# A small GpSimd instruction behind every row gather of a graph network's two edge layers

## What was changed

Behind each gather of a table supertile's block GpSimd runs one more instruction, and waits for its end before it goes on. In the first edge layer it is a memset of a spare tile of 128 x 128. In the last it is the compare of one block of the destinations of the table supertile eight back, work that VectorE did before for a whole supertile at once; for the first eight table supertiles it is the memset. To have the destinations in time, gathers are asked for eight supertiles further ahead in program order, and the destinations of the last eight supertiles are made behind all gathers.

```diff
+    pause = sb(life, "pause", [P, 128])
...
                 for j in range(SUP):
                     r_tok_[g] = r_in[b].by(pool.indirect_dma_start(
                         rows[b][:, j, :], None, t1_dram, bass.IndirectOffsetOnAxis(ap=idxA[:, k * SUP + j:k * SUP + j + 1], axis=0)), 16)
+                    link(pool, pool.memset(pause[:, :], 0.0))
...
-            RG, RT, MC = 6, 12, 2 * F + 1
+            RG, RT, MC, DST_BACK = 6, 12, 2 * F + 1, 8
...
                 for j in range(SUP):
                     rt_tok[g] = r_in[b].by(pool.indirect_dma_start(
                         table_rows[b][:, j, 0:RC], None, t3_dram, bass.IndirectOffsetOnAxis(ap=idxA[:, k * SUP + j:k * SUP + j + 1], axis=0)), 16)
+                    if g < DST_BACK:
+                        link(pool, pool.memset(pause[:, :], 0.0))
+                    else:
+                        make_dst_part(g - DST_BACK, j)
+
+            def make_dst_part(g, j):
+                col = GK[g] * SUP + j
+                dstg_tok[g] = c_dstg.by(pool.tensor_scalar(dstG[g % 4][:, j, :], iota128[:, 0:WIN], dloc[:, col:col + 1], None, ALU.is_equal))
+                pool.wait_ge(*dstg_tok[g])
+
+            def last_dst(g):
+                pool.wait_ge(*a_tok[GK[g - 4]])
+                for j in range(SUP):
+                    make_dst_part(g, j)
...
+            def ask_ahead(i, asked):
+                made = [g + DST_BACK + 1 for z in range(max(i - 1, 0)) for g in after[z]]
+                upto = max([g + 1 for g in after[i]] + made + [asked])
+                for g in range(asked, min(upto, len(GK))):
+                    fetch_table_rows(g)
+                return min(upto, len(GK))
...
                 if i < n:
-                    for g in after[i]:
-                        fetch_table_rows(g)
+                    asked = ask_ahead(i, asked)
...
                     for g in after[i - 2]:
-                        dstg_tok[g] = make_dst(dstG[g % 4], GK[g], a_tok[GK[g - 4]] if g >= 4 else None)
                         rows_tok[g] = weigh_rows(g)
...
                     for g in after[i - 2]:
                         k = GK[g]
+                        if g >= len(GK) - DST_BACK:
+                            last_dst(g)
                         add_up(k, dstG[g % 4], table_rows[g % RT], MC, rows_tok[g], dstg_tok[g])
                         put_sums(k)
```

More of the change, by code:

```diff
@@ L2111, in relation_layer @@
             c_xt, c_w = (Counted(nc, f"pe_{x}") for x in ("turned", "expanded"))
-            c_xkept = Counted(nc, "act_turned")
+            c_xkept, c_dstg = Counted(nc, "act_turned"), Counted(nc, "pool_table_dsts")
             keys_tok, hot_tok, ty_tok, gat, selt, fold_tok, G_tok, w_tok, prod_tok, e_tok, msg_tok, a_tok, sum_tok = ({} for _ in range(13))
@@ L2338, in put_sums @@
                 o_out[h].by(act.dma_start(m3_dram[bass.ds(base, WIN), h, :], sums[h][at, :]), 16)
+            def ask_ahead(i, asked):
[4 more added lines that the diff above has]
+                return min(upto, len(GK))
+            asked = 0
             TILES = [0] + [FIRST_TILES + 4 * i for i in range(PLAIN - 1)] + [NT]
```

## The program it belongs to

```python
# L1: 8 edge types
A = edge_emb[edge_type].reshape(-1, 16, 16)
msg = jnp.einsum('emh,eh->em', A, features[edge_src])
m = jax.ops.segment_sum(msg, edge_dst, num_segments=6250)   # then a GRU step
...
# L3: 90 edge types
h_src = h[src]
z_src = h_src @ Ws.T; z_dst = h[dst] @ Ws.T; z_e = he @ Ws.T
e = jnp.concatenate([z_src, z_e, z_dst], axis=1) @ Wa.T
msg = jnp.einsum('ei,eio->eo', h_src, W_rel[rel_type]) * e
h_out = jax.ops.segment_sum(msg, dst, num_segments=n_nodes)
```

## The kernel as it stood

| what | value |
| --- | --- |
| time, median of 3 | 3860.91 us (3850.5 to 3862.48) |
| profiled execution: its own time / span | 3863.14 us / 3859.2 us |
| TensorE (PE) busy | 3445.1 us, 89% |
| VectorE (DVE) busy | 2701.0 us, 70% |
| GpSimd (POOL) busy | 2038.2 us, 53% |
| ScalarE (ACT) busy | 1302.3 us, 34% |
| granted TensorE clock, mean | 0.94 |

### Profiler output for the unedited kernel

The page is one execution under the profiler, slowest core; times in us unless marked ns, Lnnn a source line. Parts: engine busy times, 40 slices in busy tenths (PEclk is TensorE's granted clock), DMA queues, the critical chain, the costliest instruction groups (busy, mean ns, idle before and its releaser), DMA issues. The chain is left out here.

```text
span 3859.2 us, 77557 instructions
## 1 busy us (share of the span) xinstructions
PE 3445.1 (89%) x28548; PEld 2059.7 (53%) x28548; DVE 2701.0 (70%) x6415; ACT 1302.3 (34%) x2874; POOL 2038.2 (53%) x1856
## 2 busy tenths in 40 slices
PE   6878878999999977998898988667899999999996
PEld 4656654554455544554444444334566666666664
DVE  8999993332221137887777777455899999999986
ACT  6899980001100002333333333206322222222221
POOL 1000000883000006888888888516777777777776
PEclk8999998999899979999999999778999999999997
DMA  6444437856163383222222222478422222222221
GB/s 167 64 93 64 93 80 315 325 207 261 42 256 146 146 332 90 61 61 53 56 54 53 57 53 57 122 266 337 142 53 54 51 55 50 55 50 53 53 50 39
DMA packets 471193, 445.60 MB, mean 115 GB/s; under 512 B 357553, under 2 KB 406609, under 8 KB 459675
## 3 DMA queue, kind: packets, MB, share of 16 engines
q1 hardware_dynamic: 389178, 391.82, 32.1%
q0 software_dynamic: 55216, 38.70, 6.0%
q10 hardware_dynamic: 26417, 10.05, 1.0%
HBM read 346.18 MB, written 95.85 MB: 115 GB/s over the span
## 5 line engine op out<-in xcount | busy, mean ns | idle before, releaser
L1814 POOL DMA_INDIRECT rows<-typed_table,ring x640 | 815.9, 1275 | 203.8 <-issue 194.7
L1408 PE MATMUL L_ps<-ring,L_T 128*128 128x448 fp8e4 (+1 forms) x4606 | 675.6, 388 | 37.6 <-DMA ring<-adj 33.7
L2239 PE MATMUL l_ps_g<-ring,h_part 128*128 128x512 f16 x2660 | 639.3, 380 | 6.8 <-DVE ring L2221 6.8
L1408 PEld LDWEIGHTS L_ps<-ring,L_T 128*128 128x128 f16 (+1 forms) x4606 | 329.3, 105 | 370.2 <-issue 66.5
L2205 POOL DMA_INDIRECT l_rows<-typed_table,l_idxA x384 | 435.1, 1133 | 117.0 <-issue 116.1
L2205 POOL DMA_INDIRECT ring<-typed_table,l_idxA x384 | 432.2, 1125 | 117.0 <-issue 116.7
L620 PE MATMUL cells<-keys,lows 128*128 128x147 f16 (+5 forms) x2744 | 373.3, 283 | 119.6 <-DVE keys L581 104.3
L2245 ACT ACTIVATE l_sel<-l_ps_g 128x512 f16<-128x512 f32 x380 | 226.9, 597 | 720.6 <-PE l_ps_g L2239 717.8
L1875 DVE TENSOR_TENSOR dinvB<-G,tyh 128x1024 f16<-128x1024 f16 x244 | 288.2, 1223 | 216.1 <-ACT G L1862 216.1
L1420 DVE SCALAR_TENSOR_TENSOR L_Y<-L_ps,L_scale,dinvB 128x448 f32<-128x448 f32 x84 | 57.4, 683 | 488.4 <-PE L_ps L1408 488.3
L620 PEld LDWEIGHTS cells<-keys,lows 128*128 128x128 f16 x2744 | 287.0, 141 | 203.1 <-DVE keys L581 169.8
(11 more groups left out here) (369 smaller groups left out, 4546.5 us busy)
## 6 DMA issues: line engine op xcount, KB each, us to landing
ring<-adj SPq DMA_DIRECT2D x67, 2744.0 KB, 10.9
adj<-ring SPq DMA_DIRECT2D x14, 2744.0 KB, 9.1
typed_table<-ring SPq DMA_DIRECT2D x49, 765.0 KB, 6.9
ring_fifth<-src_div_mod_rows SPq DMA_DIRECT2D x122, 256.0 KB
l_krow<-src_div_mod_rows SPq DMA_DIRECT2D x95, 256.0 KB
l_trow<-type_row SPq DMA_DIRECT2D x106, 180.0 KB
attr<-in_he POOLq DMA_DIRECT2D x25, 512.0 KB, 6.1
klast<-last_keys SPq DMA_DIRECT2D x81, 128.0 KB
```

Source lines behind the costliest of these rows:

```text
L1408: ins = pe.matmul(bank[at:at + rows, 0:CH], d["T"][q][:, k, 0:rows], ring[r][:, k, :], start=n < side, stop=n >= NT - side, tile_position= ...
L1814: r_tok_[g] = r_in[b].by(pool.indirect_dma_start(rows[b][:, j, :], None, t1_dram, bass.IndirectOffsetOnAxis(ap=idxA[:, k * SUP + j:k * SUP ...
L2239: ins = pe.matmul(ps_g[p][:, 0:HE], parts[p][:, j, :], hot[b][:, j, h * HE:(h + 1) * HE], start=j == 0, stop=j == GJ - 1)
```

## Timing with the edit

Change in run time: +14.3%.

The changed kernel takes 4406.8 us (median of 8, 4394.39 to 4414.87) against 3854.21 us before in the same series: ratio 1.1427, 95% interval 1.1407 to 1.1447, slower by about 552 us. The profiled execution has a span of 4398.7 us against 3859.2 us.

The account below looks back on a forecast made before the run. The prediction took GpSimd's row gathers to set the pace of both edge layers; 128 us for memsets plus 192 us for compares, less perhaps 70 us, gave about +250 us: 4,110 us, range 3,780 to 4,260.

Parts of the forecast that it names:

- The sum: Both edge layers: 640 x 0.2 = 128 us and 768 x 0.25 = 192 us, less perhaps 70 us: about +250 us.
- That a longer chain costs its whole length: Both edge layers: GpSimd's gathers set the pace, about 1,020 and 1,101 us; 1,408 small waited-for instructions enter this chain.
- The price of the compare: Last layer: a 64-column compare takes at most a two-input operation's 0.292 us; counted as 768 x 0.25 = 192 us.
- Shorter waits behind VectorE: Gathers would wait less behind VectorE; together with a shorter tail, perhaps 70 us off.
- The end of the layer: Last layer's tail: shorter, with the last eight supertiles' compares behind all gathers; within the perhaps 70 us off.
- The first layer: First edge layer: a memset of 128 columns takes 0.1 to 0.2 us; counted as 640 x 0.2 = 128 us.
- the strongest way to the other side: Both layers: pauses return gathers to 0.94 us, costing less than the 0.33 and 0.19 us excess; about 3,770 us; faster 0.33.

## Looking back

### Why the prediction was wrong in size, and right in direction

The prediction said slower, since GpSimd's chain of gathers paces both edge layers and 1,408 small instructions, each waited for, lengthen it. It gave 4,110 us, about +250, and at most 4,260. The kernel took 4,407.

**The main cause is the compare on GpSimd in the last layer.** It takes 0.621 us on average and stands behind all but the first 64 of the 768 gathers, in a chain whose lengthening nothing hides. A block there takes 1.958 us where it took 1.434, so the gathers of that layer take 1,504 us where they took 1,101: 403 of 540 us in the trace. With the compare replaced by a memset of the same block, and every wait and the order kept, the same stretch took 1,156 us and the kernel 4,055.

**The sum.** The prediction added 128 us for memsets and 192 for compares and took off 70 for shorter waits of gathers and a shorter end. In the traces the memsets among the gathers took 194 us, the compares among them, with the short gaps in front of them, 461 us, gathers and their gaps became 178 us shorter, the end became 69 us longer, and the first gathers began 8 us earlier: together 538 of the 540 us, the rest rounding. The compares, 461 us for 192, are the term that missed most.

**That a longer chain costs its whole length: right.** GpSimd's gathers followed one another with gaps of 0.30 us before, and after with 0.27 us and the small instruction between them. TensorE went from 600 to 462 busy us in the 600 us between 3,000 and 3,600. That the gathers alone set the pace of the last layer before is not shown, since TensorE had no idle time there either. That lengthening them lengthens the kernel is: a memset behind every gather, with the compares left on VectorE, made the gathers of the two layers 77 and 156 us longer and the span 222. TensorE's granted clock in that stretch fell from 1.00 to 0.87, so that part of it ran at the lower of its levels (1.2 GHz for 2.4). This came together with the idle time: in the kernel with the memset for the compare the same stretch had 561 busy us and a clock of 0.98.

**The price of the compare: the step that failed.** The prediction took 0.25 us for an instruction that took 0.621. It had the price from a two-input operation of 64 columns that took 0.292 us in a stage where VectorE did other work, and called that an upper bound. Another operation on the same number of columns isn't a bound. The compare's median is 0.476 us, 0.10 of which is the column of destinations that it reads (0.376 with a constant instead), and the mean is a further 0.145 higher, since compares wait behind VectorE's operations, too: the 145 of 768 that began while VectorE made the one-hots of a matmul supertile took 1.23 us on average, the others 0.48. This timeline of GpSimd in the changed kernel shows one:

```profile
3600.72 1.07 POOL L2207 DMA_INDIRECT ring<-typed_table,l_idxA  x1 [0.27 <-POOL ring L2216]
3601.82 1.88 POOL L2216 TENSOR_SCALAR ring<-iota,dloc 128x64 f32<-128x64 f32 x1
3603.97 1.00 POOL L2207 DMA_INDIRECT ring<-typed_table,l_idxA  x1 [0.27 <-POOL ring L2216]
3605.01 0.47 POOL L2216 TENSOR_SCALAR ring<-iota,dloc 128x64 f32<-128x64 f32 x1
```

and VectorE's over the same time:

```profile
3599.42 2.65 DVE L2236 TENSOR_SCALAR ring<-l_krow,W 128x1024 f16<-128x1024 f16 x6 [0.44 <-PE l_ps_g L2255]
3601.99 0.47 DVE L2237 TENSOR_SCALAR ring<-l_klast,W 24x1024 f16<-24x1024 f16 x1
3602.39 0.47 DVE L2241 TENSOR_SCALAR l_tyh<-l_trow,iotaP 90x1024 bf16<-90x1024 f16 x1
3602.79 0.67 DVE L2246 TENSOR_TENSOR ring<-iota,dloc 128x512 f32<-128x512 f32 x1
```

The first three of VectorE's lines are compares with one tensor input, which make the one-hots; the last is a compare of two inputs, which makes destinations. GpSimd's compare of 1.88 us begins in the middle of this run and ends 0.24 us behind its end; the next takes 0.47. On VectorE one instruction of 0.67 us made the destinations of eight blocks; on GpSimd eight instructions take 8 x 0.621 = 4.97 us.

**Shorter waits behind VectorE: in the last layer they moved on to the compare.** The prediction took off 70 us for shorter waits of gathers and for a shorter end. A gather's mean stood 0.184 us above its median before (1.129 and 0.945). After, gather and compare together stand 0.178 us above theirs (1.043 and 1.010, 0.621 and 0.476). What gathers lose behind VectorE, they lose in the main to work that the change leaves there: before, 219 of the 768 began while VectorE made the one-hots of a matmul supertile (a run of compares with a two-input one behind it), took 1.55 us on average and account for 132 of the 142 us above 0.944 us. What VectorE's relief is worth was measured alone: with 92 of its 96 table compares left out and no pauses, the kernel gained 0.2%.

**The end of the layer: the wrong sign.** The prediction thought it shorter. The stretch behind the last gather grew from 22 to 91 us, since sums that need the destinations of eight supertiles back are themselves eight supertiles back when the last gather is done. With two back in place of eight that stretch took 32 us, while the gathers took no less (1,532 us); with memsets for the compares and eight back it took 87. The eight-back order costs the end and isn't what slows the gathers.

**The first layer: the right kind, too high.** 640 x 0.2 = 128 us were set down for the memset. It took 0.278 us, 178 us in all, but the gathers became 0.141 us shorter on average, 90 us in all, and the gaps 13 us: 76 us net. This part of the strongest way to the other side, that a pause lets gathers lose less to VectorE, was there. It gives back a little over half of the pause's price and no more. Part of the waiting moved here, too: a memset took 0.218 us undisturbed, and 0.40 us on average where it began in VectorE's one-hot compares of 1,024 columns (201 of 640). In the last layer gathers lost less to VectorE before (1.129 us on average against 1.275), and the same memset there, with the compares left on VectorE, cost 156 us net in 768 blocks.

The Trainium skill, SBUF — State Buffer, Who interferes with whom, says that a VectorE instruction with two SBUF inputs contends with a GpSimd instruction that reads SBUF and not with one that only writes it. The traces agree: in the kernel with a memset behind every gather and the compares left on VectorE, the 160 gathers that began beside such a compare took 1.40 us on average for 0.95; in the kernel with the memset for the compare, the 54 memsets of 64 columns that began beside one took 0.164 us, as beside reductions (0.165). The same section says that such operations did not stall a GpSimd-issued DMA in a probe; for a gather, whose instruction takes a list of offsets, these 160 show a wait, and the measurement decides. The Trainium skill, GPSIMD Engine Reference, Engine selection, puts elementwise work on VectorE and calls one-input work on GpSimd roughly line-rate. The trace agrees with the first: GpSimd's compare of 64 columns has a median of 0.476 us, VectorE's of 512 columns took 0.67 us. The second is not tested, since the compare ran in one size only.

### What to carry to other kernels

Before work goes to an engine because the engine that gives it is busy, look at whether the one that takes it is the pace: GpSimd was 53% busy over the whole span, and back to back in both layers that counted. Price an instruction that will run hundreds of times by its own kind, size and operands, add what it will wait for, and call the nearest other row an estimate, not a bound; here it was 0.25 us for 0.62. Before one operation is taken off an engine to spare another its waits, count which operations those waits stand behind; here 29 of 768 gathers met the kind that was moved. When a rule makes results late by n steps, look at the stretch behind the last input: it grows by the steps that are then left to do.

### What the runs showed of the hardware

A wait of GpSimd for its own last instruction was nearly free: the gap in front of a gather is 0.27 us behind a waited memset and 0.30 us behind another gather. The price of a small GpSimd instruction depends on its kind more than on a doubling of its size: the shortest memset of 64 columns took 0.151 us, of 128 columns 0.218, the compare of 64 columns with a constant 0.366 and with a scalar for each partition, read from SBUF, 0.440. A gather with a median of 0.95 us among memsets had one of 1.01 us among compares, with a constant or not.

What a gather loses depends on what VectorE is doing as it begins. In the last layer of the kernel before it took 0.944 us on average beside an idle VectorE, beside its reductions of 512 columns, and beside its products of 512 columns with one operand in PSUM; 1.25 us beside the fp16 compares of 1,024 columns with one tensor input; and 1.21 us beside the compare of 512 columns with two inputs from SBUF. A memset of 64 columns took 0.165 us beside the reductions, 0.164 beside the two-input compare, and 0.35 beside the fp16 compares.
